# Expert tiles: the first weights as the stationary operand, fetched per tile

### What is the reference?

```python
probs = jax.nn.softmax(h_flat @ router_w, axis=-1)
gates, idx = jax.lax.top_k(probs, TOPK)          # TOPK = 2, E = 8
gates = gates / gates.sum(-1, keepdims=True)
...
hid = jax.nn.relu(jnp.einsum('nd,edf->nef', h_flat, exp_w1) + exp_b1)   # D = 128, FF = 512
eout = jnp.einsum('nef,efd->ned', hid, exp_w2) + exp_b2
y = jnp.einsum('ned,ne->nd', eout, combine)
return x + y.reshape(x.shape)
```

### What was edited?

The first expert matmul swaps its operands: 128 by 128 blocks of the weights are stationary and the transposed tile moves, so that its result is the hidden layer already transposed, in four parts of one PSUM bank. The four transposes per tile, and VectorE's copy of their input, go away; VectorE adds the bias straight out of that bank. The first weights of all experts (2 MB) are no longer loaded at the start; SyncE reads each tile's expert from SBUF into a register and fetches that expert's 256 KB into one of four slots, at most four tiles ahead. The steps of two tiles overlap in place of three. The index tables are packed otherwise (one expert per tile for TensorE, not two), and `expert_at` is ready before `listed` is signalled. Left out of the diff are the sizes of these tables and the arithmetic that packs them.

```diff
--- before.py
+++ after.py
@@ -82,7 +82,7 @@
         ROOM = sb("ROOM", [P, NT * P])
         BIAS = sb("BIAS", [P, NT, H, S])
         EXP = sb("EXP", [P, 2 * NE * FF])
-        W1E = EXP[:, 0:NE * FF].rearrange("p (e f) -> p e f", e=NE)
+        W1S = EXP[:, 0:4 * FF].rearrange("p (w f) -> p w f", w=4)
         W2E = EXP[:, NE * FF:2 * NE * FF].rearrange("p (e c d) -> p e c d", e=NE, c=FC)
         hid = sb("hid", [P, 2, FC, GN])
         lent = [0]
@@ -213,9 +213,10 @@
         listed = sem("listed"); paired = sem("paired"); pads_ready = sem("pads_ready"); pads_done = sem("pads_done"); spare_done = sem("spare_done")
         gate_act = sem("gate_act"); gate_dve = sem("gate_dve")
 
+        w1_ld = [sem(f"w1_ld{c}") for c in range(4)]
         tile_ld = [sem(f"tile_ld{c}") for c in range(4)]; tile_st = [sem(f"tile_st{c}") for c in range(4)]
-        e_T, e_in, e_h, e_hc, e_hT, e_add, e_relu, e_y, e_yc = (
-            signal(n, lead=2) for n in ("e_T", "e_in", "e_h", "e_hc", "e_hT", "e_add", "e_relu", "e_y", "e_yc"))
+        e_T, e_in, e_h, e_add, e_relu, e_y, e_yc = (
+            signal(n, lead=4 if n == "e_y" else 2) for n in ("e_T", "e_in", "e_h", "e_add", "e_relu", "e_y", "e_yc"))
 
         y_idx = signal("y_idx"); y_ld = [signal(f"y_ld{k}", 16 * GT) for k in range(2)]; y_add = signal("y_add", 2)
         r_mul = signal("r_mul", GT); r_swp = signal("r_swp", GT); r_x = signal("r_x", GT, lead=1)
@@ -292,16 +293,15 @@
         def tile_pipeline(eng, step):
 
 
-            step(Place(-1, 1), True, False, False, False)
-            step(Place(-1, 2), True, True, False, False)
-            step(Place(-1, 3), True, True, True, False)
+            step(Place(-1, 1), True, False, False)
+            step(Place(-1, 2), True, True, False)
+            step(Place(-1, 3), True, True, True)
             with eng.Fori(0, (LIST - 3) // 4) as j:
                 for q in range(4):
-                    step(Place(j, q), True, True, True, True)
+                    step(Place(j, q), True, True, True)
             j = (LIST - 3) // 4
-            step(Place(j, 0), False, True, True, True)
-            step(Place(j, 1), False, False, True, True)
-            step(Place(j, 2), False, False, False, True)
+            step(Place(j, 0), False, True, True)
+            step(Place(j, 1), False, False, True)
 
         def pipeline(eng, iteration):
 
@@ -382,7 +382,6 @@
                     sp.dma_start(X[:, :, :], x_view).then_inc(ld_x, 16)
             for k, (dst, src) in enumerate(rest):
                 sp.dma_start(dst, src, allow_slow_non_contiguous=True).then_inc(ld_angles if k < N_ANGLES else ld_rest, 16)
-            sp.dma_start(W1E[:, :, :], a["L0_cond_exp_w1"].rearrange("e d f -> d e f")).then_inc(ld_exp, 16)
             sp.dma_start(W2E[:, :, :, :], a["L0_cond_exp_w2"].rearrange("e (c p) d -> p e c d", p=P)).then_inc(ld_exp, 16)
             for dst, src in ((B1E[:, :, :], a["L0_cond_exp_b1"].rearrange("e (c p) -> p e c", p=P)),
                              (B2E[:, :, :].rearrange("p e d -> p (e d)"), on_all(a["L0_cond_exp_b2"].rearrange("e d -> (e d)")))):
@@ -404,6 +403,17 @@
                 sp.dma_start(hrows[bass.ds(row, P), :], hBD[:, 0, 0, :]).then_inc(pads_done, 16)
             sp.wait_ge(listed, 1)
             first_rows = [sp.value_load(row_at[0:1, c:c + 1], min_val=0, max_val=NE * REGION + (SPARE - 1) * P) for c in range(4)]
+            w1_view = a["L0_cond_exp_w1"].rearrange("e d f -> d e f")
+
+            def load_w1(place, d):
+
+                expert = sp.value_load(expert_at[0:1, bass.ds(place.at(d), 1)], min_val=0, max_val=NE - 1)
+                if d:
+                    hold(sp, e_h, place.at(d - 4))
+                sp.dma_start(W1S[:, place.slot(d), :], w1_view[:, bass.ds(expert, 1), :].rearrange("d o f -> d (o f)")).then_inc(w1_ld[place.slot(d)], 16)
+
+            for i in range(4):
+                load_w1(Place(0, i - 2), 0)
             for c in range(2):
                 sp.wait_ge(scattered[c], NG // 2 * 16 * 2 * GT)
             sp.wait_ge(pads_done, 16 * NE)
@@ -423,11 +433,14 @@
 
             for i in range(3):
                 load(Place(0, i - 2), 4)
+                load_w1(Place(0, i - 2), 4)
+            store(Place(0, -2))
             with sp.Fori(0, (LIST - 7) // 4) as j:
                 for q in range(4):
                     load(Place(j, q + 1), 4)
-                    store(Place(j, q - 2))
-            for i in range((LIST - 7) // 4 * 4, LIST):
+                    store(Place(j, q - 1))
+                    load_w1(Place(j, q + 1), 4)
+            for i in range((LIST - 7) // 4 * 4 + 1, LIST):
                 store(Place(i // 4, i % 4 - 2))
             with sp.Fori(0, NG // 2) as i:
                 for p in range(2):
@@ -712,14 +725,14 @@
             act.wait_ge(gate_dve, 1)
             act.activation(g2[:, :], m2[:, :], ACT.Exp).then_inc(gate_act, 1)
 
-            def step(place, ahead, first, middle, last):
+            def step(place, ahead, first, middle):
                 if ahead:
                     hold(act, e_T, place.at(1))
                     hold(act, e_h, place.at(-1))
                     act.activation(tile_inT[:, place.slot(1) % 2, :], PS[:, 2 + place.slot(1) % 2, 0:P], ACT.Copy).then_inc(e_in.sem, 1)
-                if middle:
-                    hold(act, e_add, place.at(-1))
-                    hd = hid[:, 0, 2 + place.slot(-1) % 2, :]
+                if first:
+                    hold(act, e_add, place.at(0))
+                    hd = hid[:, 0, place.slot(0), :]
                     act.activation(hd, hd, ACT.Relu).then_inc(e_relu.sem, 1)
             tile_pipeline(act, step)
             act.wait_ge(vb_ones, 2)
@@ -965,7 +978,9 @@
...
-            dve.tensor_copy(row_at[:, :], rowf).then_inc(listed, 1)
+            then(dve.tensor_copy(row_at[:, :], rowf))
+            then(dve.tensor_scalar(listf, listf, float(NE - 1), None, ALU.min))
+            dve.tensor_copy(expert_at[:, :], listf).then_inc(listed, 1)
...
@@ -1022,24 +1032,19 @@
             assert n[0] == D_WIDX, n[0]
             dve.wait_ge(ld_exp_b, 32)
 
-            def step(place, ahead, first, middle, last):
+            def step(place, ahead, first, middle):
                 if first:
-                    c = place.slot(0) % 2
+                    c = place.slot(0)
+                    expert = dve.value_load(expert_at[0:1, bass.ds(place.at(0), 1)], min_val=0, max_val=NE - 1)
                     hold(dve, e_h, place.at(0))
-                    hold(dve, e_hT, place.at(-2))
-                    dve.tensor_copy(hid[:, 0, c, :], W[c][:, :]).then_inc(e_hc.sem, 1)
+                    hold_apart(dve, e_y, place.at(-4))
+                    dve.tensor_tensor(hid[:, 0, c, :].rearrange("p (c n) -> p c n", c=FC), PS[:, c % 2, :].rearrange("p (c n) -> p c n", c=FC),
+                                      bc(B1E[:, bass.ds(expert, 1), :].rearrange("p o c -> p (o c)"), P), ALU.add).then_inc(e_add.sem, 1)
                 if middle:
-                    c = place.slot(-1) % 2
+                    c = place.slot(-1)
                     expert = dve.value_load(expert_at[0:1, bass.ds(place.at(-1), 1)], min_val=0, max_val=NE - 1)
-                    hold(dve, e_hT, place.at(-1))
-                    hold_apart(dve, e_y, place.at(-3))
-                    dve.tensor_tensor(hid[:, 0, 2 + c, :].rearrange("p (c n) -> p c n", c=FC), PS[:, c, :].rearrange("p (c n) -> p c n", c=FC),
-                                      bc(B1E[:, bass.ds(expert, 1), :].rearrange("p o c -> p (o c)"), P), ALU.add).then_inc(e_add.sem, 1)
-                if last:
-                    c = place.slot(-2)
-                    expert = dve.value_load(expert_at[0:1, bass.ds(place.at(-2), 1)], min_val=0, max_val=NE - 1)
-                    hold(dve, e_y, place.at(-2))
-                    dve.wait_ge(tile_st[c], place.round(-2) * 16 + 16)
+                    hold(dve, e_y, place.at(-1))
+                    dve.wait_ge(tile_st[c], place.round(-1) * 16 + 16)
                     dve.sem_inc(passed["DVE"])
                     dve.tensor_tensor(tile_out[:, c, :], W[2 + c % 2][:, 0:P], B2E[:, bass.ds(expert, 1), :].rearrange("p o d -> p (o d)"), ALU.add).then_inc(e_yc.sem, 1)
 
@@ -1257,46 +1262,40 @@
             pe.wait_ge(dve_set, D_WUS)
             hold(pe, a_row, NG - 1)
             hold(pe, placed, NG - 1, 3)
-            pe.wait_ge(ld_exp, 32)
-            eight = [None]
-
-            def step(place, ahead, first, middle, last):
-
-                if isinstance(place.j, int):
-                    two = pe.value_load(pair_at[0:1, place.at(1):place.at(2)], min_val=0, max_val=NE * NE - 1)
-                else:
-                    if place.q == 0:
-                        eight[0] = pe.value_load(eight_at[0:1, bass.ds(place.j, 1)], min_val=0, max_val=NE ** 8 - 1)
-                    two = eight[0] // NE ** (2 * place.q) % (NE * NE)
-                first_expert, last_expert = two // NE, two % NE
```

(52 more changed lines are left out.)

### What did one profiled run look like?

The page is one execution under the profiler, slowest core; times in us unless marked ns, Lnnn a source line. Parts: engine busy times, 40 slices in busy tenths (PEclk is TensorE's granted clock), DMA queues, the critical chain, the costliest instruction groups (busy, mean ns, idle before and its releaser), DMA issues.

```text
span 728.0 us, 17300 instructions
## 1 busy us (share of the span) xinstructions
PE 502.0 (69%) x5185; PEld 355.6 (49%) x5186; DVE 422.8 (58%) x1252; ACT 262.9 (36%) x454; POOL 320.9 (44%) x433
## 2 busy tenths in 40 slices
PE   0333333029999999998056689787988888888573
PEld 0122222006677677775025557465666656565442
DVE  0588886806666666665246374756586666553502
ACT  0621222003333333332022455563728364655140
POOL 3777767567995000000557181725454463221200
PEclk9999999999999999999558888988979798999775
DMA  5597777633211111111111010000000010000000
GB/s 138 113 254 142 145 134 145 124 105 94 76 54 51 50 53 51 54 50 33 29 30 27 6 31 15 24 12 23 23 23 23 18 28 16 2 16 2 14 1 15
DMA packets 119190, 40.92 MB, mean 56 GB/s; under 512 B 86702, under 2 KB 113186, under 8 KB 119138
## 3 DMA queue, kind: packets, MB, share of 16 engines
q1 hardware_dynamic: 113906, 29.43, 18.4%
q0 software_dynamic: 5232, 10.77, 5.3%
HBM read 27.90 MB, written 12.27 MB: 55 GB/s over the span
## 4 chain that ended last, share of the span: by engine, by line
PE 36%; issue 20%; SPq 16%; POOL 11%; DVE 8%; ACT 6%; DMA 1%; POOLq 1%; DVEq 0%
PE W L1290 10%; PE W L1299 9%; SPq L397 8%; POOL ROOM L582 6%; PE PS L1282 4%; SPq L389 2%; POOL EXP L591 2%; ACT EXP L770 2%; SPq L384 2%; PE PS L1276 2%; SPq L380 2%; PE W L1432 2%; PE W L1433 1%; POOL big L608 1%; DVE st L819 1%
## 5 line engine op out<-in xcount | busy, mean ns | idle before, releaser
L591 POOL TENSOR_TENSOR EXP<-EXP,mx 128x512 f32<-128x512 f32 x32 | 33.6, 1051 | 111.8 <-DVE mx L1089 111.6
L1290 PE MATMUL W<-EXP,hid 128*128 x568 | 78.2, 281 | 1.7 <-ACT hid L723 1.0
L723 ACT ACTIVATE hid<-hid 128x512 f32<-128x512 f32 x71 | 44.7, 630 | 91.0 <-DVE hid L1036 91.0
L1299 PE MATMUL W<-EXP,ROOM 128*128 x142 | 75.7, 616 | 1.3 <-issue 1.3
L542 POOL DMA_INDIRECT expert_in_rows<-ROOM,pos_g x64 | 63.9, 998 | 24.2 <-issue 18.7
L1290 PEld LDWEIGHTS W<-EXP,hid 128*128 128x128 f32 x568 | 68.9, 191 | 9.0 <-issue 8.9
L582 POOL DMA_INDIRECT ROOM<-expert_out_rows,pos_g x64 | 62.8, 981 | 20.1 <-issue 17.4
L1030 DVE COPY hid<-W 128x512 f32<-128x512 f32 x71 | 49.1, 691 | 35.8 <-PE W L1299 33.4
L1036 DVE TENSOR_TENSOR hid<-PS,B1E 128x512 f32<-128x512 f32 x71 | 49.1, 691 | 24.3 <-issue 15.6
L572 POOL COPY EXP<-vm 128x64 f32<-128x64 f32 x2 | 0.4, 230 | 116.0 <-PE W L1290 116.0
L1331 PE MATMUL W<-wv,EXP 128*32 128x128 f32 x1024 | 38.9, 292 | 7.6 <-DVE EXP L1097 7.6
(11 more groups left out here) (276 smaller groups left out, 1089.7 us busy)
## 6 DMA issues: line engine op xcount, KB each, us to landing
BIAS<-fside_Bx16xSxS_dram SPq DMA_DIRECT2D x128, 64.0 KB
ROOM<-expert_in_rows SPq DMA_DIRECT2D x71, 64.0 KB
expert_out_rows<-ROOM SPq DMA_DIRECT2D x71, 64.0 KB, 1.5
EXP<-L_cond_exp_w_dram SPq DMA_DIRECT2D x1, 2048.0 KB, 10.8
out_dram<-ot SPq DMA_DIRECT2D x8, 256.0 KB, 2.3
expert_in_rows<-ROOM,pos_g POOLq DMA_INDIRECT x64
ROOM<-expert_out_rows,pos_g POOLq DMA_INDIRECT x64, 2.6
w<-L_cond_W_dram SPq DMA_DIRECT2D x2, 256.0 KB
```

Of the source, the lines that this page charges most:

```text
L591: pool.tensor_tensor(Sc[:, c, :, :], Sc[:, c, :, :], bc(mx[:, c, :], S), ALU.subtract).then_inc(c_sub.sem, 1)
L723: act.activation(hd, hd, ACT.Relu).then_inc(e_relu.sem, 1)
L1290: ins = pe.matmul(W[2 + c][:, 0:P], hid[:, 0, 2 + c, k * P:(k + 1) * P], W2E[:, bass.ds(last_expert, 1), k, :].rearrange("p o d -> p (o d) ...
L1299: pe.matmul(W[c][:, :], tile_inT[:, c, :], W1E[:, bass.ds(first_expert, 1), :].rearrange("p o f -> p (o f)"), start=True, stop=True).then_ ...
```

### How long did it take before?

| what | before |
|---|---|
| time, median of 3 runs | 729.82 us |
| span of the profiled execution | 728.0 us |
| TensorE matmuls busy, share of the span | 502.0 us, 69% |
| TensorE weight loads busy | 355.6 us, 49% |
| VectorE busy | 422.8 us, 58% |
| ScalarE busy | 262.9 us, 36% |
| GpSimd busy | 320.9 us, 44% |
| first tile loads issued (L422) | at 155.83 us |
| first gather after the tiles (L582) | at 346.95 us |
| DMA share and rate from 290 to 310 us | 0.18, 52 GB/s |
| longest share of the chain of waits: L1290, L1299, SyncE's queue at L397 | 10%, 9%, 8% |

### What happened to the run time?

Run time went up by 3.1%.

The changed kernel takes 751.18 us (median of 4 runs, 747.4 to 752.53) against 729.41 us of the kernel before beside it: a ratio of 1.0313, 95% interval 1.027 to 1.0357. It is slower, by 22 us.

A forecast was written before the change was run, and what follows sets the result against it. SyncE's queue was to bound the expert tiles at 3.0 us each: +30 us for looped tiles, -5 at the end, the start about even, so +25, less a little for perhaps cheaper reads: 752 us, 8 times in 10 within 725 to 766.

The forecast's parts named there:

- The cost of a round: SyncE's queue, per expert tile: load 1.2, store 0.6 and weight fetch 1.2 us, 3.0 us against TensorE's 2.52 before.
- The register read: SyncE's queue: a transfer with its read costs 1.20 us; issues without one came 0.69 us apart, store put at 0.6.
- TensorE's own pace: Expert tiles: without transposes and PSUM copy, TensorE and partners alone need about 2.05 us a tile, against 2.52 before.
- The strongest way to the other side: Expert tiles: read overlaps the issue before it, queue needs about 2.0 us, TensorE's 2.05 holds, 698 us; chance of faster 0.2.
- The start: Before the tiles: four weight fetches add some 3 us, a 2 MB load less gives back about as much.
- The sum: Whole kernel: +30 us looped tiles, -5 us at the end, +25, less a little for perhaps cheaper reads: 752 us.
- the loop: Expert tiles: about 65 looped tiles at +0.47 us each, +30 us.
- the end: Last tiles, already loaded, run at TensorE's pace and one drain step is gone: -5 us.

### Why was the prediction right?

The forecast was slower, 752 us within 725 to 766; 751.18 us was measured.

- **The main cause: SyncE's queue, not TensorE, bounds the expert tiles after the change.** Each tile now costs the queue a load, a store and a weight fetch, two of them with a register read, 3.00 us in all, more than the 2.51 us at which TensorE ran before. It was shown from both sides. With the stores moved to ScalarE's queue and the same bytes moved, the kernel took 713.2 us. With only the third transfer added to the kernel before, into buffers nobody reads, it took 760.4 us against 726.4. With no fetch behind the first four tiles it took 701.3 us, and TensorE was the bound again.
- **The cost of a round** was put at 3.0 us, 1.2 + 0.6 + 1.2, from the gap between a store and the next load in the kernel before and the spacing of the pad writes and bias loads. The timeline of the changed kernel shows 1.17, 0.61 and 1.18 us, and 3.00 us a round over the loop. Rows of an engine's queue price an added issue well, if the gap before the issue is counted and not just the 0.33 us that the issue itself shows.
- **The register read** was priced at 0.6 us, the difference between an issue with it (1.2 us) and one without (0.6). With the read taken out of the looped fetches alone, and all bytes still moved, the round fell by 0.60 us and the kernel took 710.3 us.
- **Not the bytes.** A quarter of each weight fetch left the time at 748.5 us, although TensorE's wait for weights fell from 30.3 to 18.3 us. The landing took about 2.5 us in the changed kernel, in the chain of waits, and 1.82 to 1.90 with a quarter of the bytes. The Trainium skill, page "DMA: Bandwidth & Descriptors", section "Anatomy of one DMA — SWDGE (gpsimd) path", fits 2.0 us plus the bytes over 436,000 per us for DMAs issued from GpSimd, which gives an estimate of 2.6 us for 256 KB and 2.15 for 64 KB; the chain's 2.45 to 2.73 us, issued from SyncE, agree with the first, and its 1.82 to 1.90 us lie below the second.
- **Two queues.** The same page, section "Rules for kernel authors", says that spreading transfers over issuing engines brings no bandwidth and saves only the issuing time of the sequencer. The run with the stores on ScalarE's queue agrees: what was short here was just that time, and the kernel took 713.2 us in place of 751.2.
- **TensorE's own pace** was forecast at 2.05 us a tile, and with the fetches left out it measured 2.17. The forecast took the four transposes at their 0.60 us on the timeline, of which 0.45 us a tile was on the chain of waits. It also had the first expert matmul get shorter as eight short passes, 0.89 us against 1.02, but it took the two numbers from two views: 0.89 us is a piece of the chain, counted from the end of the group before it, and 1.02 us a duration on the timeline. Within one view the passes are longer: 1.06 us against 1.02 on the timeline, 0.90 against 0.85 in the chain. (The terms as written, 2.52 less 0.60 less 0.13, make 1.79 us; how 2.05 came of them is not said.) So the gain is 0.34 us a tile, not 0.47. It was off the path in the changed kernel and did no harm to the sum.
- **The strongest way to the other side** was that the register read overlaps the issue before it, the queue needs 2.0 us a tile and TensorE sets the pace, 698 us. The read did not overlap: taking it out shortened the round by 0.60 us. What TensorE's pace alone gives is the 701.3 us of the kernel without looped fetches.
- **The start** was put at zero: some +3 us for four weight fetches ahead of the first tile loads, and as much back for a 2 MB load less. It was -3.3: the four fetches cost 4.7 us between the pads and the first loads, and the bias loads and pads came 8.0 us sooner. Both sizes were too small, and part of the error cancelled. Of the 8.0 us, 7.5 are one issue, that of the expert biases behind the expert weights, 12.89 us before and 5.43 after. That the 2 MB load now gone is what made this issue long was not isolated by a run; it is read from the two traces.
- **The sum** for the tiles was +30 for 65 looped tiles and -5 for the last ones, which TensorE finishes at its own pace. The stretch from the first tile loads to the first gather grew by 24.4 us (191.1 to 215.5), in other parts: +26.2 up to the last tile load, since only the last 49 rounds cost the full 0.49 us (+24.1) and the tiles before them ran on slots filled ahead (+2.1), and -1.8 behind it. So the loop was put 4 us too high and the end 3 us too low. That the forecast came within 1 us is luck: beside these, 3 us were taken off because the reads might be cheaper, which they were not, and the start gave back 3.3 us that were not in the sum, while 1.6 us more passed behind the first gather. The mechanism and the cost of a round do not rest on that luck.

### What carries over to other kernels?

Before work is moved from a busy engine to a transfer per tile, add up the queue that issues it: every issue with the gap in front of it, and the register read that picks its address, against the time of a tile. Here an issue of 0.33 us cost 1.2 us with its read, so the queue was full although its issues covered only 1.02 of the 3.00 us of a round, and the queue that had 53 us of waiting in it was full with one more per tile. A wait on a landing is no proof of bandwidth: look whether the transfer was asked for as early as its slots allow, and whether the queue that asks for it ever waits.

### What did the runs show of the hardware that had not been expected?

- The spacing of a transfer with a register read (1.18 us behind the store) did not change with its size: the issue of a 256 KB fetch and that of a 64 KB one both show 0.33 us.
- Leaving out the read shortened the gap before the fetch by 0.78 us (1.18 to 0.40) but the round only by 0.60: the fetch's own issue grew from 0.33 to 0.42 us, and the load after it started 1.42 us later in place of 1.25, on the mean over the loop.
- Eight passes with 128 moving columns show 1.06 us on the timeline where they follow the group before them closely (first tiles, 165 to 181 us), and 1.15 us where TensorE had waited before them, at a granted clock of 1.00 in both stretches.
- One issue on SyncE's queue, the load of the expert biases behind the expert weights, held the queue for 12.89 us with two loads of 2 MB ahead of it and for 5.43 us with one (read from two traces, not isolated by a run).
